# Reciprocal softmax sums of a pair of heads: from a spread copy with four transposes to one small transpose with a store and two loads

## The chip, the cores and the metric

The kernel runs on one core of a Trainium2 chip. Five engines work side by side, each with its own instruction queue: PE (TensorE, matmuls and transposes, writes to PSUM), DVE (VectorE), ACT (ScalarE), POOL (GpSimd) and SP (SyncE, which here only issues DMAs). They order themselves by semaphores that the kernel sets and waits on by hand. The metric is the device time of one execution in microseconds.

## The reference, cut to what matters

Eight batches of 512 tokens with 128 features go through a layer norm; on its output run an attention with 16 heads of 64 and a position bias, and a mixture of experts (31 experts, three per token, and a shared one). Both are added to the input.

```python
q = (hidden_states @ Wq).reshape(B, S, H, dh)
...
scores = jnp.einsum('bqhd,bkhd->bhqk', q, k) * scale + position_bias
probs = jax.nn.softmax(scores, axis=-1)
ctx = jnp.einsum('bhqk,bkhd->bqhd', probs, v).reshape(B, S, H * dh)
attn_output = ctx @ Wo
```

The kernel leaves the division of the softmax to the end: it takes exponentials, multiplies them with the values, and only then scales each query's column of the context by the reciprocal of that query's sum. These reciprocals are what the change is about.

## The kernel before, in words

After a prologue (layer norm, shared expert, routing) the attention of batches 0 and 1 runs, then the experts, then the attention of batches 2 to 7. These six batches take most of the time, and the change touches them alone.

The attention works on pairs of heads: eight pairs a batch, numbered p = 8 i + hp over the whole kernel, 0 to 63; pair 63 is called END. A pair has eight score tiles of 128 queries by 512 keys (two heads, four blocks of queries), and the loop of `attend` makes one tile per slot m. k = m % 8 is the slot within the pair. Each engine has its own `attend` with the same slots, written out by hand; the order in which a slot's parts stand in the code is the order in its engine's queue.

What happens to one tile: PE makes the scores (L1216, L1217), DVE adds the bias and finds the smallest value (L693; the scores are negated), ACT takes the exponential and sums it along the row (L890), PE turns the tile three slots later (L1141), ACT copies the turned tile out of PSUM (L871), and PE multiplies the turned tiles with the values in the next pair's slots 1 and 5 (L1161). PE also projects keys (slot 3), queries (slot 6) and, in some pairs, values; tokens are turned in the seventh pair of a batch.

The reciprocals of pair p are worked in pair p + 1:

- slot 0, DVE: `invert` (L538) takes the reciprocals of the sums, an array of 128 queries by 8 (four blocks, two heads). `spread_out` (L543) copies it to 128 x 512, each value 64 times over, once per feature of its head.
- slot 2, PE: `turn_shares` (L1148) transposes that in four blocks of 128 x 128. Now each query's reciprocal stands in 64 partitions, in the layout of the context (64 features of each head by 512 queries).
- slot 2 on ACT: `copy_shares` (L877) copies the 128 x 512 result from PSUM to `shares`. It stands after the slot's exponential and its copy of a turned tile. It waits until the `context` before it has read `shares`.
- slot 7 (6 in the last pair), DVE: `context` (L549) multiplies the context in PSUM with `shares` and writes `ctxT`.
- slot 0 of pair p + 2, PE: `mix` (L1169) multiplies `ctxT` with the output weights. It waits for `context`.

Pair END has a way of its own: in `end_phase` DVE, not ACT, copies the shares.

SP's queue in this part is nearly empty: once a batch a loop loads the shared expert's sums (L332) and the tokens of the next batch (L328), 256 KB each; the sums are released by DVE in the second pair of a batch. POOL gathers the experts' outputs for one batch at a time through its own DMA queue. The output of a batch is stored from ACT's queue (L937, at the end in two halves at L1040). In the prologue SP loads the bias strips (L308): 128 partitions read 3584 B each out of one row of 4 KB.

## Time and profile before

| what | value |
|---|---|
| time, median of 3 runs | 1110.06 us (1108.03 to 1111.01) |
| time of the profiled execution | 1110.34 us |
| its span, first to last instruction | 1108.5 us |
| PE busy | 1078.4 us, 97% |
| PE weight loads busy | 781.2 us, 70% |
| DVE busy | 867.1 us, 78% |
| ACT busy | 871.1 us, 79% |
| POOL busy | 451.8 us, 41% |
| mean granted TensorE clock | 0.999 |

The time of the execution is longer than the span by what lies before the first and after the last instruction. Busy is the time in which an engine runs at least one instruction; matmuls overlap one another and their ends are modelled, so for PE the chain of work says more than the busy share. The clock stayed at its upper level throughout.

### The profile page before, as it was taken

The numbers are of one execution on the slowest core, as the hardware profiler recorded it, in microseconds if no ns is written. First come the engines' busy times: TensorE is split into PE (matmuls) and PEld (weight loads), VectorE is DVE, ScalarE is ACT, GpSimd is POOL, SyncE is SP. The second block draws the span as 40 slices with busy tenths as digits, with TensorE's granted clock in tenths as the row PEclk, the third lists the DMA queues.
The fourth block names the chain that finished last, engine by engine and source line by source line (L and its number), as shares of the span: only waits on it lengthen the run. The fifth ranks groups of instructions, "written<-read, shape, count | busy, mean of one in ns | idle before, by whom it ended". The sixth has DMA issues, their size and how long they took to land.

```text
span 1108.5 us, 22465 instructions
## 1 busy us (share of the span) xinstructions
PE 1078.4 (97%) x6981; PEld 781.2 (70%) x6981; DVE 867.1 (78%) x2669; ACT 871.1 (79%) x2016; POOL 451.8 (41%) x501
## 2 busy tenths in 40 slices
PE   6999999999999999999999999999999999999998
PEld 3666667767699876677677777677677777677765
DVE  6798887887666688788877887778778877788774
ACT  4777788788767787887888887887888787887785
POOL 4210377773033278677844710183007600471012
PEclk9999999999999999999999999999999999999999
DMA  6792022214168611112210210011001200021000
GB/s 212 222 412 79 10 70 68 79 58 154 48 195 236 189 54 48 46 34 64 63 34 1 68 39 1 2 49 57 2 1 32 65 11 1 1 65 33 1 1 11
DMA packets 70245, 78.00 MB, mean 70 GB/s; under 512 B 8000, under 2 KB 56896, under 8 KB 70000
## 3 DMA queue, kind: packets, MB, share of 16 engines
q1 hardware_dynamic: 37456, 36.64, 10.3%
q0 software_dynamic: 11296, 25.71, 7.8%
q10 hardware_dynamic: 21376, 14.21, 4.1%
q8 instruction: 59, 0.97, 0.4%
q14 instruction: 58, 0.48, 0.1%
HBM read 47.11 MB, written 29.43 MB: 69 GB/s over the span
## 4 chain that ended last, share of the span: by engine, by line
PE 87%; DVE 6%; issue 3%; ACT 1%; DMA 1%; POOLq 0%; ACTq 0%; DVEq 0%; POOL 0%; SPq 0%
PE bank L1161 21%; PE bank L1141 19%; PE bank L1216 9%; PE bank L1217 9%; PE bank L1169 6%; PE bank L1055 4%; PE bank L1057 4%; PE bank L1056 4%; PE bank L1291 3%; PE bank L1148 3%; PE bank L1299 2%; DVE ctxT L549 2%; PE bank L1282 1%; PE bank L1101 1%; DVE arena L693 1%
## 5 line engine op out<-in xcount | busy, mean ns | idle before, releaser
L890 ACT ACTIVATE arena<-arena,zmin 128x512 f32<-128x512 f32 x512 | 371.2, 725 | 123.4 <-DVE zmin L693 118.6
L693 DVE CUSTOM_DVE_ANT_0 arena<-bank,strip 128x512 f32<-128x512 f32 x512 | 351.0, 688 | 99.7 <-issue 90.1
L871 ACT COPY arena<-bank 128x512 f32<-128x512 f32 x512 | 294.8, 577 | 60.3 <-PE bank L1141 57.6
L1141 PEld LDWEIGHTS bank<-mirror,arena 128*128 128x128 f32 x2048 | 240.9, 140 | 112.4 <-issue 38.2
L1141 PE MATMUL bank<-mirror,arena 128*128 128x128 f32 x2048 | 314.0, 276 | 5.5 <-ACT arena L871 5.2
L1161 PE MATMUL bank<-arena 128*64 128x256 f32 x2048 | 249.1, 385 | 0.5 <-ACT arena L871 0.5
L1216 PE MATMUL bank<-keys,q_high 128*128 128x512 f32 x512 | 247.2, 483 | 0.6 <-DVE zmin L693 0.5
L1161 PEld LDWEIGHTS bank<-arena 128*64 128x64 f32 x2048 | 135.9, 136 | 102.7 <-issue 42.7
L1217 PE MATMUL bank<-keys,q_low 128*128 128x512 f32 x512 | 202.5, 395 | 0.0
L474 POOL TENSOR_TENSOR xin_rest<-xr,xin_rest 128x512 f32<-128x512 f32 x8 | 10.3, 1282 | 336.5 <-DVE q_high L529 334.7
L1216 PEld LDWEIGHTS bank<-keys,q_high 128*128 128x128 f32 x512 | 96.8, 189 | 24.5 <-issue 15.7
L1217 PEld LDWEIGHTS bank<-keys,q_low 128*128 128x128 f32 x512 | 97.4, 190 | 22.3 <-issue 14.1
L458 POOL DMA_INDIRECT picked<-expert_outputs,slot_b x96 | 92.2, 960 | 33.6 <-issue 28.1
L465 POOL DMA_INDIRECT arena<-in_L_ffn_Be_dram,expert_b x96 | 92.1, 959 | 29.3 <-issue 29.3
L533 DVE TENSOR_TENSOR keys<-bank,keys 64x512 fp32r<-64x512 f32 x128 | 88.1, 688 | 13.8 <-ACT keys L864 10.2
L890 ACT ACTIVATION_READ_ACCUMULATOR arena<-arena,zmin 128x1 f32 x512 | 97.7, 191 | 0.0
L521 DVE SCALAR_TENSOR_TENSOR q_low<-bank,q_own 64x512 fp32r<-64x512 f32 x128 | 87.8, 686 | 2.8 <-ACT q_own L859 1.9
L692 DVE MEMSET zmin<- 128x1 f32 x512 | 30.2, 59 | 61.9 <-PE bank L1217 57.9
L864 ACT CAST keys<-bank 64x512 fp32r<-64x512 f32 x128 | 74.6, 583 | 1.6
L1169 PE MATMUL bank<-ctxT,wo 128*128 128x512 f32 x126 | 69.1, 630 | 3.2 <-DVE ctxT L549 0.8
L438 POOL COPY arena<-arena 128x257 f32 x64 | 26.8, 419 | 89.6 <-DMA arena<-in_expert_rows_dram 45.7
L529 DVE CAST q_high<-q_own 64x512 fp32r<-64x512 f32 x128 | 59.9, 468 | 1.7
(182 smaller groups left out, 1445.2 us busy)
## 6 DMA issues: line engine op xcount, KB each, us to landing
expert_slots<-picked SPq DMA_DIRECT2D x16, 512.0 KB, 12.5
picked<-expert_slots SPq DMA_DIRECT2D x32, 256.0 KB, 3.7
expert_outputs<-arena ACTq DMA_DIRECT2D x32, 256.0 KB, 3.9
strip<-bias_by_position SPq DMA_DIRECT2D x16, 448.0 KB, 5.9
xr<-normalised POOLq DMA_DIRECT2D x12, 256.0 KB, 3.4
arena<-in_expert_rows_dram ACTq DMA_DIRECT2D x1, 2698.5 KB, 11.1
arena<-_attn_hidden_states_dram SPq DMA_DIRECT2D x8, 256.0 KB, 4.4
normalised<-arena SPq DMA_DIRECT2D x2, 1024.0 KB, 6.8
```

What stands on the lines that cost most here:

```text
L458: g.indirect_dma_start(out=picked[:, t, k, :], out_offset=None, in_=expert_dram[:, :], in_offset=bass.IndirectOffsetOnAxis(ap=slot_b[:, t, ...
L465: g.indirect_dma_start(out=biases[:, t, k, :], out_offset=None, in_=Be2[:, :], in_offset=bass.IndirectOffsetOnAxis(ap=expert_b[:, t, k:k + ...
L521: last = w.scalar_tensor_tensor(reversed_rows(q_low[own, parity, a, :]), tiles(source[own, :]), -SCALE, reversed_rows(q_own[own, :].bitcas ...
L533: w.tensor_tensor(keys[half_of(1 - a), parity, a, :], source[half_of(a), :], keys[half_of(a), parity, a, :].bitcast(F32), ALU.subtract).th ...
L693: w.tensor_tensor_reduce(out=probs[:, m % RING, :], in0=score_bank[m % 2][:, :], in1=strip[:, u, (QT - 1 - qt) * P:(QT - 1 - qt) * P + S], ...
L871: a_.copy(pT[:, half % 2, a, :, m % 2 * P:(m % 2 + 1) * P], turn_bank[m % 2][:, :].rearrange("p (k q) -> p k q", k=QT)).then_inc(pT_ready, 1)
L890: a_.activation(tile, tile, ACT.Exp, bias=zmin[:, k:k + 1], scale=-1.0, accum_out=psums[:, parity, qt, a:a + 1]).then_inc(exped, 1)
L1141: last = T.transpose(turn_bank[m % 2][:, kt * P:(kt + 1) * P], probs[:, m % RING, kt * P:(kt + 1) * P], mirror[:, :])
L1161: last = T.matmul(ctx_bank[half_of(a), rows], v[h * 2 // H][:, kt, h % (H // 2) * DH:(h % (H // 2) + 1) * DH], pT[:, part, a, kt, :], star ...
L1169: T.matmul(att_bank[:, :], wo[:, hp, :], ctxT[:, hp % 2, :], start=hp == 0, stop=hp == HP - 1).then_inc(mixed, 1)
L1216: T.matmul(score_bank[m % 2][:, :], q_high[:, parity, a, rows], keys[:, parity, a, :], start=True, stop=False)
L1217: T.matmul(score_bank[m % 2][:, :], q_low[:, parity, a, rows], keys[:, parity, a, :], start=False, stop=True).then_inc(scored, 1)
```

## The change

For pairs 16 to 62 (batches 2 to 7 but for END) the reciprocals go another way. The pairs named in `WIDE` (0 to 15 and 63) keep the old one.

- DVE: no `spread_out`. `context` waits on `shares_loaded` as well.
- PE: `turn_shares` transposes the 128 x 8 array of reciprocals itself, one transpose with 8 rows as its result, and waits for the reciprocals instead of the spread copy.
- ACT: `copy_shares` copies 8 x 128 to `sums_row` in place of 128 x 512 to `shares`.
- SP: `load_shares` stores `sums_row` to a DRAM array (8 rows of 512 B, so that each head's 512 reciprocals lie in a row of 2 KB), waits until it has landed and until `context` has read the old `shares`, and loads each head's row into 64 partitions of `shares`, two loads of 128 KB. The DRAM array has two halves that pairs use in turn. SP's loop over batches is written out, and the loads of sums and tokens stand among those of the shares: after the trip of a batch's first pair.

```diff
--- before.py
+++ after.py
@@ -61,6 +61,7 @@
         bias_dram = nc.dram_tensor("bias_by_position", [H, REL + 1], F32)
         xn_dram = nc.dram_tensor("normalised", [NT, P, D], F32)
         shared_dram = nc.dram_tensor("shared_outputs", [B, D, S], F32)
+        sums_dram = nc.dram_tensor("reciprocal_sums", [2, 2 * S], F32)
         slots_dram = nc.dram_tensor("expert_slots", [ETILES * SLOTS, D], F32)
         expert_dram = nc.dram_tensor("expert_outputs", [ETILES * SLOTS, D], F32)
 
@@ -100,6 +101,7 @@
         keys = sb("keys", [P, 2, 2, S], F32R)
         probs = part_of_arena(0, RING).rearrange("p (r s) -> p r s", r=RING)
         spread = part_of_arena(RING, 1).rearrange("p (t a d) -> p t a d", t=QT, a=2)
+        sums_row = part_of_arena(RING, 1)[0:2 * QT, 0:P]
         v = [part_of_arena(first, QT).rearrange("p (t d) -> p t d", t=QT) for first in (8, 24)]
         pT = part_of_arena(16, 2 * QT).rearrange("p (g a t q) -> p g a t q", g=2, a=2, t=QT)
         ctxT = sb("ctxT", [P, 2, S])
@@ -214,6 +216,7 @@
             "q_projected", "q_high_ready", "q_low_ready", "q_ready", "k_projected", "k_high_ready", "k_ready"))
         scored, shifted, exped, turned, pT_ready = map(sem, ("scored", "shifted", "exped", "turned", "pT_ready"))
         inverted, spread_ready, shares_turned, shares_ready = map(sem, ("inverted", "spread_ready", "shares_turned", "shares_ready"))
+        sums_stored, shares_loaded = sem("sums_stored"), sem("shares_loaded")
         attended, ctx_ready, mixed, att_ready, att_turned, o_ready = map(sem, ("attended", "ctx_ready", "mixed", "att_ready", "att_turned", "o_ready"))
         dispatch_loaded, dispatched = [sem(f"dispatch_loaded{c}") for c in range(2)], [sem(f"dispatched{i}") for i in range(B)]
         xe_turned, xe_ready, he_projected, he_ready, ye_projected, ye_ready = map(sem, ("xe_turned", "xe_ready", "he_projected", "he_ready", "ye_projected", "ye_ready"))
@@ -246,6 +249,11 @@
         assert sorted(COMBINED) == list(range(B)) and EARLY == 2
 
         END = B * HP - 1
+        WIDE = (*range(EARLY * HP), END)
+
+        def wide_up_to(p):
+
+            return len([t for t in WIDE if t < p])
 
         def queries_of(part):
 
@@ -337,12 +345,27 @@
             blank = slots_dram.rearrange("(a p r) d -> a p (r d)", p=P, r=ZERO_ROWS)
             for a in range(ZERO_DMAS):
                 sp.dma_start(blank[a], zeros[:, 0:ZERO_ROWS * D]).then_inc(slots_zeroed, 16)
+            def load_shares(first, end):
+                for p in range(first, end):
+                    if p not in WIDE:
+                        base = p % 2 * 2 * S
+                        sp.wait_ge(shares_ready, cnt(p + 1))
+                        sp.dma_start(bass.AP(sums_dram, base, [[P, QT], [S, 2], [1, P]]), sums_row).then_inc(sums_stored, 16)
+                        sp.wait_ge(sums_stored, 16 * (p + 1 - wide_up_to(p)))
+                        sp.wait_ge(ctx_ready, cnt(p))
+                        for a in range(2):
+                            sp.dma_start(shares[half_of(a), :], bass.AP(sums_dram, base + a * S, [[0, DH], [1, S]])).then_inc(shares_loaded, 16)
+
             for a in range(2):
                 sp.wait_ge(shared_stored[a], 16 * B // 2)
+            load_shares(0, 1)
             sp.wait_ge(choices_kept, 1)
             load_sums(0)
+            load_shares(1, HP - 2)
             load_tokens(2)
+            load_shares(HP - 2, HP + 1)
             load_sums(1)
+            load_shares(HP + 1, EARLY * HP - 1)
 
             for i in range(B):
                 sp.wait_ge(dispatched[i], 16 * QT * TOP)
@@ -350,10 +373,12 @@
             for g in range(GROUPS):
                 sp.wait_ge(xe_turned, cnt(g - XG_RING + 1))
                 sp.dma_start(xg[:, g % XG_RING], slots_dram[g * S:(g + 1) * S, :].rearrange("(a p) d -> p a d", p=P)).then_inc(xg_loaded[g % XG_RING], 16)
-            with sp.Fori(EARLY, B - 1) as i:
+            for i in range(EARLY, B):
+                load_shares(HP * i - 1, HP * i + 1)
                 load_sums(i)
-                load_tokens(i + 1)
-            load_sums(B - 1)
+                if i < B - 1:
+                    load_tokens(i + 1)
+                load_shares(HP * i + 1, HP * i + HP - 1)
 
         @block.gpsimd
         def _(pool):
@@ -546,6 +571,8 @@
                 dve.wait_ge(attended, cnt(2 * (p + 1)))
                 dve.wait_ge(mixed, cnt(p - 1))
                 dve.wait_ge(shares_ready, cnt(p + 1))
+                if p not in WIDE:
+                    dve.wait_ge(shares_loaded, 32 * (p + 1 - wide_up_to(p)))
                 w.tensor_tensor(ctxT[:, parity, :], ctx_bank[:, :], shares[:, :], ALU.mult).then_inc(ctx_ready, 1)
 
             def sum_output(i):
@@ -709,7 +736,8 @@
                         copy_values(i + 1, 0)
                     if k == 0 and follows:
                         invert(p - 1, 1 - parity)
-                        spread_out(p - 1, 1 - parity)
+                        if p - 1 in WIDE:
+                            spread_out(p - 1, 1 - parity)
                     if begins and m in (1, 2):
                         copy_values(0, m - 1, 2 - m)
                     if begins and m in (4, 6):
@@ -874,7 +902,10 @@
             def copy_shares(p):
                 act.wait_ge(shares_turned, cnt(p + 1))
                 act.wait_ge(ctx_ready, cnt(p))
-                a_.copy(shares[:, :], proj_bank[0][:, :]).then_inc(shares_ready, 1)
+                if p in WIDE:
+                    a_.copy(shares[:, :], proj_bank[0][:, :]).then_inc(shares_ready, 1)
+                else:
+                    a_.copy(sums_row, proj_bank[0][0:2 * QT, 0:P]).then_inc(shares_ready, 1)
 
             def attend(i, first, last, early=False):
                 for m in range(SCORES):
@@ -1142,8 +1173,14 @@
                 last.then_inc(turned, 1)
 
             def turn_shares(p, queries):
-                pe.wait_ge(spread_ready, cnt(p + 1))
+                if p in WIDE:
+                    pe.wait_ge(spread_ready, cnt(wide_up_to(p + 1)))
+                else:
+                    pe.wait_ge(inverted, cnt(p + 1))
                 pe.wait_ge(q_low_ready, cnt(queries))
+                if p not in WIDE:
+                    T.transpose(proj_bank[0][0:2 * QT, 0:P], rsum[:, p % 2, :, :].rearrange("p t a -> p (t a)"), mirror[:, :]).then_inc(shares_turned, 1)
+                    return
                 for t in range(QT):
                     last = T.transpose(proj_bank[0][:, t * P:(t + 1) * P], spread[:, t, :, :].rearrange("p a d -> p (a d)"), mirror[:, :])
                 last.then_inc(shares_turned, 1)
```

## Rows read from the trace of the kernel before

**Rows 1.** Page, part 1: engine busy us (share of the span) x instructions.

```profile
PE 1078.4 (97%) x6981; PEld 781.2 (70%) x6981; DVE 867.1 (78%) x2669; ACT 871.1 (79%) x2016; POOL 451.8 (41%) x501
```

**Rows 2.** Page, part 4: the chain that ended last, shares by engine.

```profile
PE 87%; DVE 6%; issue 3%; ACT 1%; DMA 1%; POOLq 0%; ACTq 0%; DVEq 0%; POOL 0%; SPq 0%
```

**Rows 3.** Chain in time order, one pair: start us, us, what.

```profile
665.35 0.24 PE bank L1217
...
668.96 0.44 PE bank L1148 x4
669.39 0.23 PE bank L1216
...
678.31 0.61 DVE ctxT L549
678.93 0.04 issue
678.97 1.12 PE bank L1169 x2
```

**Rows 4.** Timeline, four stretches: start us, us, instruction [idle <-releaser].

```profile
664.71 0.43 DVE L543 COPY arena<-rsum 128x512 f32<-128x512 f32 x1
...
665.63 0.69 DVE L693 CUSTOM_DVE_ANT_0 arena<-bank,strip 128x512 f32<-128x512 f32 x1 [0.49 <-issue]
...
670.12 0.57 ACT L871 COPY arena<-bank 128x512 f32<-128x512 f32 x1
...
670.59 0.59 ACT L877 COPY shares<-bank 128x512 f32<-128x512 f32 x1
...
671.29 0.60 PE L1141 MATMUL bank<-mirror,arena 128*128 128x128 f32 x4
...
678.23 0.69 DVE L549 TENSOR_TENSOR ctxT<-bank,shares 128x512 f32<-128x512 f32 x1
...
700.53 0.59 ACT L877 COPY shares<-bank 128x512 f32<-128x512 f32 x1
...
707.51 0.69 DVE L549 TENSOR_TENSOR ctxT<-bank,shares 128x512 f32<-128x512 f32 x1
...
1075.64 0.59 ACT L877 COPY shares<-bank 128x512 f32<-128x512 f32 x1
...
1081.91 0.69 DVE L549 TENSOR_TENSOR ctxT<-bank,shares 128x512 f32<-128x512 f32 x1
...
1089.51 0.59 ACT L877 COPY shares<-bank 128x512 f32<-128x512 f32 x1
...
1094.43 0.69 DVE L549 TENSOR_TENSOR ctxT<-bank,shares 128x512 f32<-128x512 f32 x1
```

**Rows 5.** Grouped lines, 388:1095 us: xcount | busy us, mean ns | idle.

```profile
L1148 PE MATMUL bank<-mirror,arena 128*128 128x128 f32 x188 | 28.2, 273 | 0.0
...
L543 DVE COPY arena<-rsum 128x512 f32<-128x512 f32 x47 | 27.3, 581 | 1.6
```

**Rows 6.** DMA issues: out<-in queue op xcount, KB each, median us to landing.

```profile
xs<-normalised SPq DMA_DIRECT2D x7, 256.0 KB, 3.1
...
out_dram<-o ACTq DMA_DIRECT2D x5, 256.0 KB, 2.2
...
out_dram<-o ACTq DMA_DIRECT2D x2, 128.0 KB, 1.8
```

**Rows 7.** Line L308, the 16 strip loads, 448 KB each.

```profile
DMA to landing us min/median/max: 3.7/5.9/11.0
```

**Rows 8.** Timeline, SP's queue: an issue of a 256 KB load.

```profile
758.66 0.35 SPq L332 DMA_DIRECT2D shared<-shared_outputs  x1
```

**Rows 9.** Page, part 5: ACT's read of its row sums, one column.

```profile
L890 ACT ACTIVATION_READ_ACCUMULATOR arena<-arena,zmin 128x1 f32 x512 | 97.7, 191 | 0.0
```

**Rows 10.** Windows: stretch, us, busy by engine, granted clock, DMA share, GB/s.

```profile
653.80:668.80 15.00, 14.95 (x98) 10.58 (x97) 11.71 (x37) 12.16 (x28) 0.00 (x0) 1.00 0.01 2
759.50:764.00 4.50, 4.50 (x32) 3.45 (x31) 4.00 (x13) 4.45 (x12) 2.13 (x2) 1.00 0.56 164
```

## The prediction

> **What bounds the kernel now.** I read five views, from coarse to fine. The page's busy times come first [rows 1]: TensorE (PE) is busy 97% of the span, VectorE (DVE) 78%, ScalarE (ACT) 79%. Busy PE time is modelled, so by itself it proves little; the chain of work that ended last comes second [rows 2], and it gives PE 87% and DVE 6%. So an instruction taken off PE is worth its place in that chain, and one taken off DVE or ACT is worth nothing unless it stands there. Third, the chain in order of time over one pair of batch 4 [rows 3]: one piece of PE follows the next, with one exception, at the seam of two pairs, where PE waits for `context` (L549 on DVE, 0.61 us) before `mix` (L1169). L549 itself starts when DVE has shifted tile 7 of the pair, whose scores PE made, so that seam moves with PE. Fourth, the timeline of that stretch shows where `copy_shares` (L877) stands and how long its result then lies unused [rows 4]. The grouped lines give counts and means [rows 5], and the DMA rows the price of what is new [rows 6 to 8].
>
> **What is taken off PE.** Of the four transposes of a pair (L1148) one stays. The four take 0.44 us in the chain, 668.96 to 669.39 [rows 3], so 0.11 us each; the record of one is 273 ns long [rows 5], because records of neighbours overlap. The chain decides what a removed one gives back: 3 x 0.11 = 0.33 us a pair. The 188 transposes of the stretch are 47 pairs, the ones with numbers 16 to 62 [rows 5]. **47 x 0.33 = 15.5 us.**
>
> The one that stays loads 8 columns in place of 128. Its price lies between nothing and the 0.11 us of its neighbours; I take 0.11, since the other operand (the mirror) stays 128 by 128. At nothing the gain grows by 47 x 0.11 = 5.2 us.
>
> The Trainium skill ("TensorE: Matmul & The Clock Gate", Part 4: PE-mode transpose) puts a 128 x 128 transpose at about 275 ns inside a kernel. The record agrees (273 ns), the pace in the chain doesn't (0.11 us). By 275 ns the three would give 47 x 0.825 = 38.8 us; that is the second rival below, by the row's 273 ns.
>
> **What is taken off DVE and ACT.** `spread_out` (L543, mean 0.58 us, 47 times [rows 5]) goes from DVE. It stands behind tile 0, and DVE then idles 0.49 us until PE's next scores (L1217, done at 665.59) [rows 3, 4]; hidden by PE, so it gives nothing. `copy_shares` shrinks on ACT from 128 x 512 (0.59 us) to 8 x 128. Lower bound: the 191 ns that ACT takes for one column [rows 9]; upper: 0.59 us; a line through both gives 0.29 us for 128 columns, which I take. ACT is not on the chain there either, so it gives nothing, but it brings everything behind it on ACT forward by up to 0.3 us. That matters, because PE arrives 0.33 us earlier at what follows. The tightest place I find: PE's turn of tile 1 in slot 4 starts at 671.29 and needs the bank that ACT empties from 670.12 to 670.69 [rows 4]. That copy stands ahead of `copy_shares` and hangs on scores made before the transposes, so it doesn't move. PE would come at 670.96, still 0.27 us behind it. If that cover is gone, the gain of a pair shrinks by what is missing (third rival). PE's turn now waits for the reciprocals rather than the spread copy, which is earlier; no cost.
>
> **What is added: a trip through memory.** After ACT's copy, SP stores 8 rows of 512 B, waits, and issues two loads that each repeat one 2 KB row over 64 partitions. `context` waits for both. Terms, from the start of the copy:
> - the copy 0.29 us (0.19 to 0.59);
> - SP sees the semaphore: estimated at 0.1 us, from the 0.04 us between DVE's end and PE's start at the seam [rows 3]; twice, 0.2;
> - the store: 128 KB land in 1.8 us, 256 KB in 2.2 [rows 6]; a line through both gives 1.4 at no bytes. I take 1.6 (1.4 to 2.2);
> - the loads, 256 KB in all: 3.1 us is the median for 256 KB on SP's queue [rows 6]. Above: 3.7, the fastest of the 16 strip loads (L308, 448 KB each), which also read one row of 4 KB over and over [rows 7]. Below: the 1.8 of 128 KB. I take 3.1;
> - the second load is issued one issue later, 0.35 us [rows 8].
>
> Sum: 0.29 + 0.2 + 1.6 + 3.1 + 0.35 = **5.5 us** (3.9 to 7.0).
>
> What there is: from the start of L877 to that of L549, less the 0.33 us by which PE now comes earlier [rows 4]. Usual pair: 678.23 - 670.59 = 7.64, so 7.31 us; 39 pairs have this or more. Those read in the sixth pair of a batch, a shorter one without values or tokens (6): 707.51 - 700.53 = 6.98, so 6.65. Pair 61: 6.27, so 5.94. Pair 62, read in the last and shortest pair: 4.92, so 4.59. So a trip of 5.5 is covered in 46 pairs and late by 0.95 us in one; behind the late `context` stand DVE's last tile and PE's `mix`, so the 0.95 counts in full. At 7.0 us: 6 x 0.35 + 1.06 + 2.41 = 5.6 us. At 3.9: nothing.
>
> Beside other transfers: the DMA engines are 0.01 busy in the usual pair and 0.56 busy in the worst stretch, where the sums, tokens and gathers meet [rows 10]. There the trip can stretch; its spare 1.8 us is the cover.
>
> **What is moved.** SP's loads of sums and tokens now queue behind a pair's trip: about 6 us later. Their readers come in the next batch or five pairs on; nothing waits. POOL's queue is untouched. SP itself did little: what queues behind its new waits is only the next pair's trip.
>
> **Sum.** -15.5 + 0.95 = -14.5 us. The profiled execution took 1110.34 us with a span of 1108.5; the median of the runs shown is 1110.06, 0.3 below, which I neglect. Forecast: 1110.34 - 14.5 = **1095.8 us**, 1090.6 to 1100.4 by the bounds (-15.5 - 5.2 + 0.95; -15.5 + 5.6).
>
> **Rivals.**
> 1. Slower: the trip is longer than its cover in every pair. Each us over 7.31 then holds DVE, and PE behind it, once a pair. Loss(T) = 39(T - 7.31) + 6(T - 6.65) + (T - 5.94) + (T - 4.59); it eats the 15.5 at T = 7.5 us. If both legs take the 3.7 us of the strip load, T = 0.29 + 0.2 + 3.7 + 3.7 + 0.35 = 8.24: 36.3 + 9.5 + 2.3 + 3.7 = 51.8 lost, 36 us slower, **1146.6**. For it: two transfers in series and a freshly written row read by all engines. Against: stores land in 1.8 to 2.2 [rows 6], and the queue is nearly empty [rows 10]. Chance 0.11. The Trainium skill ("DMA: Bandwidth & Descriptors", Latency and other measured facts) gives memory access as 0.2 us on average and 2 us at high load, and names it as the main part of a transfer's fixed cost; that is what would bring this rival about, and the load of 0.01 speaks against it here.
> 2. A transpose is worth its record, not its pace: 47 x 3 x 0.273 = 38.5 us, **1072.8**. The gapless chain speaks against it. 0.02.
> 3. Half the gain is caught by the next thing, most likely the bank in slot 4 or the exponentials behind it: -7.25, **1103.1**. The 0.27 us of spare speaks against it. 0.06.
> 4. The trip is just long enough (7.4 to 7.6 us) to give the gain back: **1110**. 0.05.
> 5. The transpose with 8 columns costs nothing: **1090.6**. 0.06.
>
> **Chances and range.** Forecast 0.70. A measurement of this kernel can tell about 0.3% (3.3 us) from no change. Faster by more than that: 0.70 + 0.02 + 0.06 + 0.06 = 0.84; same 0.05; slower 0.11. The range takes in the forecast and rivals 3 and 5: 0.82, from 1090.0 to 1103.5.
>
> **What would show it.** In the profile after: 47 transposes with 128 x 8 loads, and the next scores 0.33 us sooner in the chain; 17 spread copies in place of 64; ACT's small copy near 0.3 us; store landing near 1.6 us, and the second load's landing 5.5 us after the copy began; DVE's idle time before L549 near zero except in the last pair, about 1 us there. A wait of L549 for a DMA in every pair would make the prediction wrong, and so would a new idle time of PE before its turns in slot 4.

## The result and the profile after

| what | before | after |
|---|---|---|
| time, median of 4 runs each | 1109.79 us (1108.03 to 1111.01) | 1099.06 us (1095.36 to 1099.62) |
| ratio, 95% interval | | 0.9888 (0.9875 to 0.9901) |
| profiled execution | 1110.34 us | 1095.36 us |
| from `context` of pair 16 to `context` of pair 62 | 688.47 us | 676.99 us |

The change makes the kernel faster: by 10.7 us in the medians, by 12.4 (11.0 to 13.9) in the ratio. The forecast was 14.5. The time of the profiled execution (1095.36) looks like the forecast (1095.8) by chance: its prologue up to the first `context`, which the change does not touch, took 78.42 us (80.94 before; 78.4 to 84.5 over the profiled executions of this study), and the stretch from `context` of pair 15 to that of pair 16, with the experts and one changed pair in it, 99.97 (100.98 before). So from here on I compare the stretch between two instructions that every kernel of this study has: the start of `context` of pair 16 and that of pair 62. Those are 46 pairs; saved in full at 0.327 us each (0.33 in the prediction) they would give 15.0 us. The trace shows 11.5.

The page's engine line and the shares of the chain by engine, after (line numbers have moved: `turn_shares` is L1182, `copy_shares` L908, `context` L576, `mix` L1206, `turn_probs` L1172, the scores L1253 and L1254, SP's store L353 and loads L357):

```profile
PE 1061.6 (97%) x6840; PEld 763.2 (70%) x6840; DVE 841.4 (77%) x2622; ACT 860.8 (79%) x2016; POOL 452.3 (41%) x501
...
PE 81%; DVE 8%; issue 5%; ACT 3%; DMA 2%; ACTq 0%; DVEq 0%; POOLq 0%; SPq 0%; POOL 0%
```

PE is the bound as before [rows 1, 2]; six hundredths of the chain have gone from it to DVE, ACT, issue and DMA. The chain in order of time over one usual pair (start us, us, what) answers to [rows 3]:

```profile
661.14 0.44 PE bank L1172 x4
661.58 0.11 PE bank L1182
661.69 0.24 PE bank L1253
...
669.89 0.45 PE bank L1172 x4
...
670.63 0.61 DVE ctxT L576
671.25 0.04 issue
671.29 1.13 PE bank L1206 x2
```

The one transpose that stays takes 0.11 us although it loads 8 columns, and the next scores follow without a gap. The seam with `context` is what it was. The grouped lines of 388 to 1085 us answer to [rows 5] (xcount | busy us, mean ns | idle):

```profile
L1182 PE MATMUL bank<-mirror,rsum 128*8 128x128 f32 x47 | 12.8, 273 | 0.0
L908 ACT COPY arena<-bank 8x128 f32<-8x128 f32 x47 | 11.7, 250 | 0.0
...
L568 DVE COPY arena<-rsum 128x512 f32<-128x512 f32 x1 | 0.4, 427 | 0.0
```

The timeline of a usual pair and of pair 62, the last, answers to [rows 4]:

```profile
663.21 0.25 ACT L908 COPY arena<-bank 8x128 f32<-8x128 f32 x1
663.48 0.64 SPq L353 DMA_DIRECT2D reciprocal_sums<-arena  x1
665.24 1.10 SPq L357 DMA_DIRECT2D shares<-reciprocal_sums  x2
670.55 0.69 DVE L576 TENSOR_TENSOR ctxT<-bank,shares 128x512 f32<-128x512 f32 x1
...
1073.92 0.25 ACT L908 COPY arena<-bank 8x128 f32<-8x128 f32 x1
1074.20 0.64 SPq L353 DMA_DIRECT2D reciprocal_sums<-arena  x1
1075.94 1.09 SPq L357 DMA_DIRECT2D shares<-reciprocal_sums  x2
1079.43 0.69 DVE L576 TENSOR_TENSOR ctxT<-bank,shares 128x512 f32<-128x512 f32 x1 [0.50 <-DMA shares<-reciprocal_sums]
```

In pair 62 DVE waits for the loads, so the trip ends there when L576 starts: 1079.43 - 1073.92 = 5.51 us from the start of the copy. Store issue to load issue is 1.74 us (1075.94 - 1074.20), load issue to the end 3.49. In the usual pair L576 starts 7.34 us after the copy and waits for nothing. The waits of 388 to 1085 us (engine line waited for: us in total, times, longest us) say how often the trip is late, and name a wait that the prediction did not have:

```profile
PE bank L1172 <- ACT arena L899: 2.8, 9, 0.7
...
DVE ctxT L576 <- DMA shares<-reciprocal_sums: 1.1, 3, 0.5
PE bank L1086 <- DVE xnT L540: 0.9, 5, 0.2
```

The trip is late in three pairs of 47 (25, 61 and 62; 1.1 us together). And five times PE itself now waits 0.19 us at the query projection for the low part of the next batch's tokens.

Pair by pair the difference to the kernel before, from the starts of L576 and L549, puts the missing 3.5 us in few places. The last two columns are experiments told below:

```text
us against before           after   after again   no_trip   one_turn
pairs 21, 29, 37, 45, 53    -0.54     -0.53        -0.54     -0.03
pair 18                     +0.54     +0.48        +0.57     -0.20
pairs 25 and 26             -0.26     -0.17        -0.27     -0.11
pairs 61 and 62             +0.43     +0.47        -0.16     -0.04
the other 36               -11.65    -11.10       -11.22    -11.68
all 46                     -11.48    -10.85       -11.62    -12.06
```

The other 36 pairs give 0.31 to 0.32 us each on the mean, nearly the gain in full. The five in the first row (a pair stands for the stretch from the `context` before its own) give 0.11 each: they run through the seventh pair of a batch, where the tokens are turned.

### The profile page after: what moved, and what is told of

Its sections match the earlier page's. It is cut to its first block, busy times and chain, and to the rows that moved or that the text cites. A ratio compares the mean times of both kernels' runs of the same rounds, so it can differ in the third digit from the quotient of the medians.

```text
span 1093.5 us, 22281 instructions
## 1 busy us (share of the span) xinstructions
PE 1061.6 (97%) x6840; PEld 763.2 (70%) x6840; DVE 841.4 (77%) x2622; ACT 860.8 (79%) x2016; POOL 452.3 (41%) x501
## 2 busy tenths in 40 slices
DMA packets 78328, 90.51 MB, mean 83 GB/s; under 512 B 9692, under 2 KB 58964, under 8 KB 78084
## 3 DMA queue, kind: packets, MB, share of 16 engines
HBM read 59.43 MB, written 29.62 MB: 81 GB/s over the span
## 4 chain that ended last, share of the span: by engine, by line
PE 81%; DVE 8%; issue 5%; ACT 3%; DMA 2%; ACTq 0%; DVEq 0%; POOLq 0%; SPq 0%; POOL 0%
PE bank L1198 20%; PE bank L1172 18%; PE bank L1253 9%; PE bank L1254 9%; PE bank L1206 6%; PE bank L1086 4%; PE bank L1088 3%; PE bank L1087 3%; PE bank L1328 3%; PE bank L1336 3%; DVE ctxT L576 2%; PE bank L1319 1%; ACT arena L899 1%; DVE arena L720 1%; DVE q_high L554 1%
## 5 line engine op out<-in xcount | busy, mean ns | idle before, releaser
L1172 PEld LDWEIGHTS bank<-mirror,arena 128*128 128x128 f32 x2048 | 240.8, 140 | 114.1 <-ACT arena L921 34.9
L1172 PE MATMUL bank<-mirror,arena 128*128 128x128 f32 x2048 | 314.2, 276 | 6.1 <-ACT arena L899 5.9
L1253 PE MATMUL bank<-keys,q_high 128*128 128x512 f32 x512 | 247.5, 483 | 1.2 <-DVE zmin L720 1.0
L1254 PE MATMUL bank<-keys,q_low 128*128 128x512 f32 x512 | 202.3, 395 | 0.0
L1253 PEld LDWEIGHTS bank<-keys,q_high 128*128 128x128 f32 x512 | 96.8, 189 | 26.9 <-issue 15.2
L1254 PEld LDWEIGHTS bank<-keys,q_low 128*128 128x128 f32 x512 | 97.4, 190 | 22.4 <-issue 14.1
L558 DVE TENSOR_TENSOR keys<-bank,keys 64x512 fp32r<-64x512 f32 x128 | 88.1, 688 | 14.2 <-ACT keys L892 10.7
L1206 PE MATMUL bank<-ctxT,wo 128*128 128x512 f32 x126 | 69.1, 630 | 3.3 <-DVE ctxT L576 1.5
```

The lines of the kernel that those rows point to most:

```text
L558: w.tensor_tensor(keys[half_of(1 - a), parity, a, :], source[half_of(a), :], keys[half_of(a), parity, a, :].bitcast(F32), ALU.subtract).th ...
L1172: last = T.transpose(turn_bank[m % 2][:, kt * P:(kt + 1) * P], probs[:, m % RING, kt * P:(kt + 1) * P], mirror[:, :])
L1206: T.matmul(att_bank[:, :], wo[:, hp, :], ctxT[:, hp % 2, :], start=hp == 0, stop=hp == HP - 1).then_inc(mixed, 1)
L1253: T.matmul(score_bank[m % 2][:, :], q_high[:, parity, a, rows], keys[:, parity, a, :], start=True, stop=False)
L1254: T.matmul(score_bank[m % 2][:, :], q_low[:, parity, a, rows], keys[:, parity, a, :], start=False, stop=True).then_inc(scored, 1)
```

## The experiments

All times are medians; a ratio is to the kernel before on the same chip, with its 95% interval, and "stretch" is the one defined above.

**The transposes alone.** The kernel before, with one of the four blocks turned in pairs 16 to 62 and nothing else changed:

```diff
-                for t in range(QT):
+                for t in range(QT if p < EARLY * HP or p == END else 1):
                     last = T.transpose(proj_bank[0][:, t * P:(t + 1) * P], spread[...], mirror[:, :])
```

> The kernel before, with one of the four transposes of L1148 in pairs 16 to 62; spread copy and wide copy stay, and there is no trip through memory. Left out: three quarters of the reciprocals are not turned. I read the stretch from the context of pair 16 to that of pair 62: 688.5 us before, 677.0 after the change, where 46 x 0.33 = 15.2 us were forecast and 11.5 came. Theory (PE's pace pays, trip mostly covered): the stretch falls by 15.2 less about 1.1, since the projection of queries in the seventh pair of a batch waits for DVE's tokens: 674 to 675. Rival (the gain came from the work that DVE and ACT no longer do): no fall, 688. If all of the missing 3.7 us is the trip's doing, 673.3.

Measured: 1098.88 us, ratio 0.9906 (0.9886 to 0.9925), stretch 676.41. That is 1.4 us over the theory's band. Taking three transposes off PE gives, alone, what the whole change gives, so the DVE copy, the shorter ACT copy and the trip together come to about nothing. And 3 us of the 15.0 are missing here already, without any trip, though in part in other pairs (pair 18 gains here): the idea that the trip had eaten them falls. In the seventh pairs the gain is 0.03 us in all; there PE waits 0.3 us for the tokens, as long as what it saved. One line of the waits from 388 us on, of this kernel:

```profile
PE bank L1055 <- DVE xnT L515: 1.5, 5, 0.3
```

**The trip alone.** The kernel before (its four transposes, its copies), with the store and the loads added; the loads go to a tile that nothing reads, and `context` waits for them:

```diff
+    sp.dma_start(bass.AP(sums_dram, base, [[P, QT], [S, 2], [1, P]]), shares[0:2 * QT, 0:P])
+    sp.wait_ge(sums_stored, ...)
+    for a in range(2):
+        sp.dma_start(unread[half_of(a), :], bass.AP(sums_dram, base + a * S, [[0, DH], [1, S]]))
```

> The kernel before with the trip added and nothing taken away: SP stores 8 rows of the shares, waits, loads two rows 64 times each into a tile that nothing reads, and the context of pairs 16 to 62 waits for both loads. Theory: from the end of ACT's copy the trip takes 5.2 us, the cover is 6.4 to 7.1 us, and 4.3 for pair 62; so about 0.9 us late there, and up to 2 us where other transfers collide: stretch 688.5 to 691. Rival (the loads slow SBUF or the queues for everyone, or are late in every pair): more than 695.

Measured: 1112.44 us, ratio 1.0014 (1.0002 to 1.0026), stretch 690.20: 1.73 us over before, as the theory had it. Of it 0.95 lie in pairs 61 and 62, and 0.50 in pair 18, where `context` does not wait for the loads.

**The spread copy kept.** The changed kernel, with DVE's copy made in every pair; in pairs 16 to 62 nothing reads it and PE does not wait for it (`sums_row` lies in another part of the arena, so that the two do not overlap):

```diff
-                        if p - 1 in WIDE:
-                            spread_out(p - 1, 1 - parity)
+                        spread_out(p - 1, 1 - parity)
...
                 if p in WIDE:
-                    pe.wait_ge(spread_ready, cnt(wide_up_to(p + 1)))
+                    pe.wait_ge(spread_ready, cnt(p + 1))
```

> The changed kernel with DVE's spread copy still made in every pair, read by nobody in pairs 16 to 62. Theory (the copy stands in DVE's idle time): stretch as after the change, 677 plus or minus 0.7. Rival (the copy's 0.43 us or more counts): 46 x 0.43 = 20 us more, 697.

Measured: 1099.56 us, ratio 0.9907 (0.9890 to 0.9924), stretch 678.42, a little over the band. Against the changed kernel it is 1.4 us more, 0.8 against its repeat below, and all of it lies in pairs 25 and 26 (+1.56 and -0.31, against +0.42 and -0.68). In pair 25 one copy meets a multiplication on POOL and takes 2.81 us; its timeline there:

```profile
526.45 2.75 POOL L504 TENSOR_TENSOR picked<-picked,gate_b 128x1536 f32<-128x1536 f32 x1
526.68 2.81 DVE L568 COPY arena<-rsum 128x512 f32<-128x512 f32 x1
```

So taking 47 copies of 0.58 us off DVE is worth about one microsecond, and here that is one such meeting.

**The long ACT copy kept.** The changed kernel with 8 x 512 copied in place of 8 x 128:

```diff
-                    a_.copy(sums_row, proj_bank[0][0:2 * QT, 0:P])
+                    a_.copy(long_row, proj_bank[0][0:2 * QT, :])
```

> The changed kernel with ScalarE's copy of the turned sums as long as it was before (8 x 512 elements in place of 8 x 128, the last 384 columns not used). Theory: the shorter copy is worth next to nothing by itself, since PE is the bound; the trip through memory starts some 0.34 us later, which costs only where it was already late (pairs 25, 61 and 62) or near it: stretch from context 16 to context 62 at 677.3 to 679 us. Rival: the 0.3 us of ScalarE per pair carry a good part of the gain, as it stands on the way from scores to transposes: 682 us or more.

Measured: 1097.10 us, ratio 0.9888 (0.9869 to 0.9906), stretch 678.48. The theory held. What the shorter copy brings lies in the seventh pairs, which lose their last tenth without it (-0.02 each where the changed kernel has -0.11), in pairs 61 and 62 (0.4 us together) and in pairs 22 and 23 (0.4 together): with the later start, `context` of pair 22 waits 0.63 us for the loads.

**Everything but the trip.** The changed kernel without store, loads and wait:

```diff
-                    if p not in WIDE:
+                    if p < 0:
                         base = p % 2 * 2 * S
...
-                if p not in WIDE:
-                    dve.wait_ge(shares_loaded, 32 * (p + 1 - wide_up_to(p)))
```

> The changed kernel without its store, its loads and the wait for them (the shares stay those of an earlier pair, so the output is not the reference's): one transpose, the short ScalarE copy and no spread copy on VectorE are left. Theory: the trip costs in the changed kernel what it cost alone on the kernel before, 1.73 us, by the pairs 18, 25, 61 and 62: stretch 675.0 to 675.7 us, still 1.5 over the 673.4 that 46 transposes saved in full would give, since the seventh pairs still wait for the tokens. Rival: the trip delays the others all along (issues, ports), and without it the full 15 us come: 673.0 to 674.

Measured: 1098.03 us, ratio 0.9889 (0.9872 to 0.9905), stretch 676.85. I had put pair 18 (+0.54) down to the trip; without it the pair is at +0.57. That theory falls, and the stretch is over its band of 675.0 to 675.7: the trip costs 0.6 us, in pairs 61 and 62, and otherwise nothing that shows beside the repeat.

**The changed kernel again.**

> The changed kernel once more, unaltered: how far the stretch from the context multiply of pair 16 to that of pair 62 repeats from one profiled execution to the next, since the other readings compare stretches of single executions. If it repeats, 676.7 to 677.3 us (677.0 before) and pair 18 at +0.5 us, pair 25 at +0.4 us against the kernel before; if the collisions with GpSimd's transfers fall anew each time, 675.5 to 678.5 with other pairs late.

Measured: 1101.01 us, ratio 0.9907 (0.9890 to 0.9924), stretch 677.62. That is a little over the expected band. The two executions differ by 0.6 us in the stretch, pairs 18 and 25 are late again, and the gain over both measurements is 10 to 11 us.

**What holds pair 18.** The timeline of the two kernels in this pair, DVE's query casts and POOL's sums alone. Before:

```profile
426.06 4.15 POOL L485 TENSOR_TENSOR xin_rest<-xin_rest,picked 128x512 f32<-128x512 f32 x3
426.95 0.67 DVE L528 CAST q_high<-q_own 64x512 fp32r<-64x512 f32 x1
427.64 1.42 DVE L529 CAST q_high<-q_own 64x512 fp32r<-64x512 f32 x1
429.83 0.67 DVE L528 CAST q_high<-q_own 64x512 fp32r<-64x512 f32 x1
430.29 1.33 POOL L490 TENSOR_TENSOR xin_rest<-xin_rest,held 128x512 f32<-128x512 f32 x1
430.50 1.41 DVE L529 CAST q_high<-q_own 64x512 fp32r<-64x512 f32 x1
```

After:

```profile
422.76 4.13 POOL L510 TENSOR_TENSOR xin_rest<-xin_rest,picked 128x512 f32<-128x512 f32 x3
423.09 1.24 DVE L553 CAST q_high<-q_own 64x512 fp32r<-64x512 f32 x1
424.34 1.41 DVE L554 CAST q_high<-q_own 64x512 fp32r<-64x512 f32 x1
426.52 0.65 DVE L553 CAST q_high<-q_own 64x512 fp32r<-64x512 f32 x1
426.97 1.34 POOL L515 TENSOR_TENSOR xin_rest<-xin_rest,held 128x512 f32<-128x512 f32 x1
427.19 1.41 DVE L554 CAST q_high<-q_own 64x512 fp32r<-64x512 f32 x1
```

And in a pair without POOL's sums, in the timeline of after:

```profile
661.90 0.41 DVE L553 CAST q_high<-q_own 64x512 fp32r<-64x512 f32 x1
662.33 0.42 DVE L554 CAST q_high<-q_own 64x512 fp32r<-64x512 f32 x1
```

A cast that takes 0.42 us there takes up to 1.4 beside POOL's sums. Before, the four take 0.67 + 1.42 + 0.67 + 1.41 = 4.17 us, after 4.71: 0.54 more, which is the pair's loss. The Trainium skill ("SBUF — State Buffer", SBUF: two separate sides) says that DVE, in a two-port mode or with two inputs in SBUF, and GpSimd hold a shared pair of ports in turn, each for a whole instruction; these rows agree, with up to 1.42 us for a cast beside an addition of 1.34. So in this pair DVE is the bound, not PE, and how much it loses depends on which casts meet which additions. The other kernels bear it out. Pair 18 less its four casts is 11.58 to 11.62 us in the kernel before, in both executions of the changed one and in the eight experiments in which its `context` does not wait for a load, while the casts take between 3.92 us (one transpose) and 4.94 (the long ACT copy).

The shorter pairs alone do not make this loss. With the trip alone, where the pairs before it are as long as before, the casts take 4.67 us and pair 18 is at +0.50; with one transpose they take 3.92 and it is at -0.20. So it hangs on where POOL's additions happen to fall, and the 4.17 us of the kernel before are one execution. What sets the meeting was not taken apart.

**The tokens, first try.** In the seventh pair's slot 5 DVE's subtraction that makes the tokens' low part goes ahead of the two for the keys:

```diff
+                    if m == TOKENS_AT + 1 and not last:
+                        low_tokens(i + 1)
                     if k == 5 and pair_after:
                         for b in range(2):
                             low_keys(p + 1, 1 - parity, b)
-                    if m == TOKENS_AT + 1 and not last:
-                        low_tokens(i + 1)
```

> The changed kernel, with VectorE's subtraction for the low part of the next batch's tokens put ahead of its two key subtractions in the slot that they share (pair 6 of a batch, slot 5). What is at issue is why the pairs read behind a seventh pair of a batch gain only 0.11 us each after the change, and exactly 0 with one transpose of four, where the others gain 0.30 to 0.35. Theory: in slot 6 the query projection waits there for the low tokens, which stand behind the two key subtractions; PE catches the whole gain of the pair at that place. Then those five pairs gain 0.2 us each more and the stretch from the context multiply of pair 16 to that of pair 62 falls from 677.0 to 675.7 to 676.1 us; the wait of the projections' weight load for the low tokens (3.3 us over the whole run after the change) falls under 2. Rival: the pair is held by ScalarE's copy of the high tokens or by the tokens' load; then the stretch stays at 676.8 to 677.3.

Measured: 1105.74 us, ratio 0.9958 (0.9944 to 0.9972), stretch 682.24. Worse by 5 us, outside what either expected. Of the two the rival named the place: it is ScalarE's copy that the subtraction waits for, 1.95 us each time, with the keys now queued behind it. From the timeline of one such pair of this kernel:

```profile
955.13 0.59 ACT L882 CAST xnT<-bank 128x512 fp32r<-128x512 f32 x1
955.75 0.69 DVE L540 TENSOR_TENSOR xnT<-bank,xnT 128x512 fp32r<-128x512 f32 x1 [1.95 <-ACT xnT L882]
```

In the changed kernel the same three steps are packed end to end; its timeline there:

```profile
946.30 0.59 ACT L882 CAST xnT<-bank 128x512 fp32r<-128x512 f32 x1
946.30 0.69 DVE L558 TENSOR_TENSOR keys<-bank,keys 64x512 fp32r<-64x512 f32 x1 [0.62 <-ACT keys L892]
...
947.03 0.69 DVE L540 TENSOR_TENSOR xnT<-bank,xnT 128x512 fp32r<-128x512 f32 x1
...
947.78 0.50 PE L1086 MATMUL bank<-xnT,wq 128*128 128x512 f32 x1 [0.19 <-DVE xnT L540]
```

**The tokens, on both engines.** ACT's copy of the tokens goes ahead of its second key copy in slot 4, and DVE's subtraction between its two key subtractions:

```diff
+                    if not last and m == TOKENS_AT:
+                        high_tokens(i + 1)
                     if k in (3, 4) and (hp < HP - 1 or not last):
                         high_keys(p + 1, 1 - parity, k - 3)
...
                             low_keys(p + 1, 1 - parity, b)
+                            if b == 0 and m == TOKENS_AT + 1 and not last:
+                                low_tokens(i + 1)
```

> The changed kernel with the tokens' copy on ScalarE put ahead of the second key copy in slot 4 of pair 6, and VectorE's subtraction of the tokens between the two of the keys in slot 5. Reason: with the subtraction put first of all VectorE stood 1.95 us in each such pair until ScalarE had made the high part, at 11.86 us after the preceding context multiply; ScalarE works without a gap from 7.6 to 12.5 us there. So it is ScalarE's order that sets the wait. Theory: the tokens come 0.6 to 0.7 us earlier, the query projection's idle time of 0.19 us before it goes in all five pairs, and they gain 0.3 as the others do: stretch 675.9 to 676.3. Rival: the second key subtraction, now 0.7 us later, holds VectorE's next shift, and what is gained in slot 6 is lost in slot 7: 676.8 or more.

Measured: 1096.69 us, ratio 0.9865 (0.9848 to 0.9881), stretch 675.74. The wait of L1086 for the tokens is gone, and the five pairs are at -0.48 to -0.58 us each, better than the 0.3 expected. The old order had cost something before the change too: the stretch from pair 0 to pair 15, which the change does not touch, falls from 224.03 us to 223.37. Some of it is lost again: pair 22 is at +0.39 and pair 46 at +0.25. There the trip is late, as the timeline of this kernel shows:

```profile
496.09 0.69 DVE L576 TENSOR_TENSOR ctxT<-bank,shares 128x512 f32<-128x512 f32 x1 [0.60 <-DMA shares<-reciprocal_sums]
...
849.59 0.69 DVE L576 TENSOR_TENSOR ctxT<-bank,shares 128x512 f32<-128x512 f32 x1 [0.45 <-DMA shares<-reciprocal_sums]
```

**A version that beats both.** That order, with pairs 18, 61 and 62 left on the old way:

```diff
-        WIDE = (*range(EARLY * HP), END)
+        WIDE = (*range(EARLY * HP), EARLY * HP + 2, END - 2, END - 1, END)
```

> The order of tokens and keys of the kernel with tokens ahead of the second key copy, and three pairs more (18, 61 and 62) left on the way of before, with four transposes and no trip: the pairs that lost time by the change (+0.54, +0.11 and +0.32 us against the kernel before). Theory: each goes back to its time before or a little under, 1.0 us in all, and the tokens bring 0.9: stretch 674.8 to 675.4, ratio to the kernel before 0.987. Rival: pair 18 is late by its neighbours' transfers and stays so, and pairs 61 and 62 give as much back by their transposes: 675.8 to 676.5.

Measured: 1095.02 us, ratio 0.9855 (0.9837 to 0.9874), stretch 675.04, in the theory's band, though not by its parts: pairs 61 and 62 are at 0.00 and +0.02 as expected, but pair 18 stays at +0.61, as it must if POOL's sums hold it, and pair 46 is at +0.54, with `context` 0.74 us late for the loads. In the same comparison the changed kernel took 1101.01 us. Of the 6 us between the two, 2.6 lie in the stretch and 0.6 in pairs 0 to 15; by the profiled executions the rest, 2.9, is the prologue (84.53 us against 81.66), which no edit touches.

**A longer trip.** The store and the wait for it made twice, and in a second kernel three times (`range(3)`):

```diff
+                        for n in range(2):
+                            sp.dma_start(bass.AP(sums_dram, base, ...), sums_row).then_inc(sums_stored, 16)
+                            sp.wait_ge(sums_stored, ...)
```

> The changed kernel with the 4 KB store and the wait for it made twice: the trip grows by the 1.74 us that lie between the store's issue and the first load's, from 5.4 to some 7.1 us in the quiet pairs, while the context multiply is due at 7.34 us from the start of the copy in 29 or so usual pairs, at 6.63 in six, 5.9 and 5.0 in pairs 61 and 62. Theory (a late context counts in full): nothing in the usual pairs, 0.5 us in the six, 1.7 more in 61 and 62 each, 0.4 in the five next to the tokens' loads, about 1.1 in the ten whose trip runs beside GpSimd's gathers: 12 to 20 us over the changed kernel, stretch at 687 to 697. Rival 1 (the slack behind the context multiply catches most): under 681. Rival 2 (the queue is filled up by more waits and the other loads come late too): over 705.

> The changed kernel with the 4 KB store and the wait for it made three times: the trip is some 8.9 us in the quiet pairs, 1.6 us over what the usual pair covers and 2.3 over what the short ones do. Theory (a late context counts in full, in each of the 47 pairs): 29 x 1.6 + 6 x 2.3 + 2 x 3.5 and 2 to 3 us in the fifteen pairs next to other transfers, 95 to 115 us over the changed kernel, stretch at 772 to 792, slower than the kernel before by 80 or more. Rival 1 (half of the lateness is caught by slack in the slots behind): 715 to 745. Rival 2 (a late multiply also holds VectorE's next shifts and so the exponentials, and costs more than its own wait): over 800.

Measured with two: 1124.83 us, ratio 1.0122 (1.0107 to 1.0138), stretch 700.15, 23 over the changed kernel, above the theory's 20 and under rival 2's bound. With three: 1220.36 us, ratio 1.0986 (1.0962 to 1.1009), stretch 796.80, 120 over, between the theory's 792 and rival 2's 800: neither band held. The wait of `context` for the loads, with two and with three stores:

```profile
DVE ctxT L577 <- DMA shares<-reciprocal_sums: 26.6, 29, 2.2
```

```profile
DVE ctxT L577 <- DMA shares<-reciprocal_sums: 104.3, 46, 5.0
```

The idle time grows by 25.5 and 103.2 us, the stretch by 23.2 and 119.8: 0.9 and 1.2 us per us. In the quiet usual pairs three stores cost 1.67 us (+1.36 against before, where the changed kernel has -0.31), as 1.6 were expected. The higher rate of three stores is not the price of lateness alone, as TensorE's granted clock falls in some pairs. Two quiet usual pairs of that kernel, 35 and 43, in which `context` waits 1.5 and 1.6 us (columns as in [rows 10]):

```profile
723.17:739.43 16.26, 14.60 (x92) 10.22 (x92) 11.34 (x36) 12.07 (x28) 0.00 (x0) 1.00 0.05 18
856.98:874.87 17.89, 16.14 (x92) 10.79 (x92) 11.35 (x36) 12.07 (x28) 0.00 (x0) 0.90 0.04 15
```

In pair 43, 0.90 of the clock is granted, so it ran in part at the lower of its two levels (1.2 in place of 2.4 GHz), and the pair is 1.63 us longer. PE stands idle at `mix` for up to 4.2 us in this kernel; which of these waits went ahead of a fall was not taken apart. Eleven of the 46 pairs have 0.83 to 0.91; at 1.6 us each that is 18 us, an estimate, and the 102 that are left are 1.0 per us. With two stores the clock is 1.00 over the stretch. So a late `context` costs 0.9 to 1.0 us per us. Much of what is lost beyond the quiet pairs lies beside POOL's gathers and loads: with two stores pairs 18, 22, 30, 38, 46 and 54 are at +0.84 to +1.51.

**No transpose at all.** The last version tried to go further: DVE's reciprocals (128 queries by 8) stored straight to memory, element by element, right after `invert`, with no transpose and no ACT copy (the sums are laid out head first for it, and `context` reads the shares in reversed order):

```diff
-  sp.wait_ge(shares_ready, cnt(p + 1))
-  sp.dma_start(bass.AP(sums_dram, base, [[P, QT], [S, 2], [1, P]]), sums_row)
+  sp.wait_ge(inverted, cnt(p + 1))
+  sp.dma_start(bass.AP(sums_dram, base, [[1, P], [P, 2 * QT]]), rsum[:, p % 2, :, :]...)
```

> The changed kernel without the last transpose and without ACT's small copy in pairs 16 to 62: SP stores the reciprocals straight from DVE's array, 1024 elements of 4 bytes, as soon as they are there (slot 0, 6 us sooner), and DVE reads the shares reversed. Theory: 46 x 0.11 = 5.0 us of PE more, and no late trips any more (about 1.5): stretch 670 to 671.5, time 6 us under the changed kernel. Rival: storing single elements takes so long that the trip outgrows its cover of 13.5 us from the reciprocals; each us beyond costs 46.

Measured: 1231.01 us, ratio 1.1092 (1.1053 to 1.1132), stretch 806.75, 130 over the changed kernel: the rival held in direction and place. SP's wait for the store, and that of `context`:

```profile
SPq L356 <- DMA reciprocal_sums<-rsum: 409.7, 39, 13.0
```

```profile
DVE ctxT L578 <- DMA shares<-reciprocal_sums: 74.1, 39, 3.8
```

The same 4 KB as 1024 pieces of 4 bytes take 9.1 us from the store's issue to the load's at the least and 13.5 at the most, where 8 pieces of 512 bytes take 1.74 to 3.35. The Trainium skill ("DMA: Bandwidth & Descriptors", Rules for kernel authors) says that a last dimension which is not contiguous becomes one descriptor per element; the page of this kernel agrees, with 58384 packets under 512 bytes where the changed kernel has 9692 (47 x 1024 = 48128 of the difference). The late `context` is not all of the 130 us: in eight places DVE stands 39 us in all, up to 6.9 at once, for a release that the trace names "remote", by none of the kernel's instructions, and the granted clock of the stretch is 0.96. What these stops are stays open.

## Why the prediction was right, and where it was not

**The direction and the mechanism** were right. PE is the bound, three transposes come off it, and 36 pairs gain 0.31 to 0.32 us each on the mean against 0.33 forecast; the experiment with the transposes alone shows that they carry the gain.

**The price of a transpose** was right: 0.11 us by the pace in the chain. The Trainium skill's 275 ns ("TensorE: Matmul & The Clock Gate", Part 4: PE-mode transpose) is the length of a record here (273 ns again); the second rival, which took the record for the price, would have given 38 us, and the transposes alone gave 12.06. The transpose with 8 columns keeps its 0.11 us, as I took it; the fifth rival falls.

**The trip** was right in size: 5.51 us measured where 5.5 was worked out, with 1.74 from store to load (1.6 and 0.1 forecast) and 3.49 for both loads (3.1 and 0.35). An issue on SP takes longer than in [rows 8], 0.64 us for the store and 1.10 for the two loads, but that lies within these terms. This is the size in quiet pairs; beside other transfers the 1.74 becomes up to 3.35. "Late by 0.95 us in one pair" was off in place: 0.50 in pair 62, 0.35 in pair 61 (2.65 us from store to load there) and 0.27 in pair 25; without the trip pairs 61 and 62 are 0.59 us shorter together. That it was covered almost everywhere held, and so did "the 0.95 counts in full" as a rule (0.9 to 1.0 us per us).

**The step that failed** is the first line of the sum: "47 x 0.33 = 15.5 us", with the claim that the tightest place behind it was PE's turn in slot 4, 0.27 us to spare. Slot 4 did hold: the wait of L1172 for ACT's copy is 2.8 us in the whole stretch (2.1 before). But a quarter of the gain was caught elsewhere, and I had looked at one usual pair and not at each kind of pair:
- In the seventh pairs 1.1 us (five times 0.22): the tokens' chain over ACT and DVE, which PE reached with no time to spare. The profile of before had the row, in its waits from 388 to 1095 us: a weight load that waits 0.2 us while its matmul does not is a place where PE has nothing left to save.

```profile
PEld bank L1055 <- DVE xnT L515: 1.0, 5, 0.2
```

- In pair 18, 0.87 us (+0.54 in place of -0.33), and in pairs 25 and 26 0.4 us: DVE is the bound where its casts meet POOL's sums. The casts of 1.4 us stood in the trace of before. The 0.54 of pair 18 measures against one execution of before and came with the trip alone too, so part of it may be the luck of that meeting. Pair 25 less its casts is 11.69 us before, 11.70 with one transpose and 11.71 without the trip: DVE-bound as well. In the changed kernel it is 12.03, with the wait of 0.27 for the loads; pair 26 makes up for that.
- In pairs 61 and 62, 1.1 us: about half by the trip, the rest is there without it too (-0.16 where -0.65 was due); what holds that rest was not taken apart.

So the third rival, "the gain is caught by the next thing", had the right mechanism with half the size and the wrong place. With these the sum is 15.0 - 1.1 - 0.9 - 0.4 - 1.1 = 11.5.

**"Worth nothing" for DVE's and ACT's copies** was nearly right: keeping either costs 0.8 to 1.5 us in the stretch, where a repeat differs by 0.6.

**The first rival** was nearer than its 0.11 said. It put the point where the gain is eaten at a trip of 7.5 us. With two stores the trip is some 7.25 us in quiet pairs and the stretch is already 11.7 us over before; between that and the changed kernel (5.5 us, 11.5 under) a straight line crosses at about 6.4 us, an estimate. The spare of 1.8 us that I gave to trips beside other transfers was nearly used up already: in pair 46 of the changed kernel the loads are issued 3.35 us after the store and 3.73 before `context`, 0.24 more than the 3.49 that quiet loads take.

## What to carry to other kernels

Before multiplying a saving per pair by the number of pairs, list the kinds of pairs and look in each for the next wait of the bounding engine, above all for weight loads that already wait a little: there the saving is caught. A latency hidden under a cover is safe by the cover's margin in the worst pair, not in the usual one; stretching it on purpose (here with a second store) tells the margin for the price of one run. And an instruction put first in its queue can stall what stands behind it: the tokens had to move on ACT and DVE together.

## What was not expected of the hardware

Casting on DVE beside additions on POOL is slower by a factor of three (1.41 us against 0.42), so a queue with its own pace, POOL's, sets the loss of single pairs. The 4 KB store costs 1.74 to 3.35 us from issue to the next issue as 8 rows and 9.1 to 13.5 as single elements. The 12.3 MB more that the changed kernel reads from memory (59.43 MB on its page, 47.11 on that of before) have no cost that shows outside three pairs.
